# A transformer block's front as one block on 122-query tiles, with folded weights and rows turned by DMA

## What was changed

The three blocks ahead of `moe` become one block, `front`. The host now lays the weights out so that every load is one contiguous row per partition. Attention works on 17 tiles of 122 queries: 128 keys, three before and three after, then hold the whole window, so the second 6-key piece goes, and values are computed for the 128 rows of each key window. The projection to 64 features is multiplied into the query and key weights (`fold`), 1 + `ca` into the weights, and `sa` becomes a bias; `exp(min(x, 0))` becomes `min(exp(x), 1)` on GpSimd. Scores have keys on partitions, so that the weighted values come out feature-major; the sums over keys are a matmul with ones, and their reciprocal is exp(-ln) on ScalarE, as are the norms' roots. Means of the second norm come from the accumulators of the projection's eviction. In 21 steps the front overlaps queries and keys of block s // 4 + 1, scores of tile s, weighted values of s - 1, the projection of s - 3 and the second norm of s - 4 (steps 0 to 11 hold queries and keys). The normed rows are turned by 8 DMA transposes of 128 x 128 for each tile, issued from SyncE behind the stores and loads of rows. The moves of w1 and w2, the squares of the slot embeddings from the fifth tile on, and the gate row `gb` go into `moe`.

```diff
+NA = 17
+NS = 21
+QT = 122
+QTINY = (1e-12 / 32.0) ** 2
...
+                def turn_xn(t):
+                    e.wait_ge(xn_ok, t + 1)
+                    for j in range(DJ):
+                        e.dma_start_transpose(
+                            xn_fm[:, j * N + t * 128:j * N + (t + 1) * 128],
+                            v_at(t, j * 128, (j + 1) * 128)).then_inc(xt_in, 16)
...
+                for t in range(NT):
+                    e.wait_ge(g_ev, G_NO[("p", t, 1)] + 1)
+                    e.dma_start(dr["x2_sp"][t * 128:(t + 1) * 128, :], xr[t % 4][:]
+                                ).then_inc(x2_out[t % 4], 16)
+                    if t + 4 < NT:
+                        e.wait_ge(a_ok, t + 1)
+                        e.wait_ge(sqx_ok, t + 1)
+                        e.wait_ge(x2_out[t % 4], 16 * (t // 4 + 1))
+                        e.dma_start(xr[t % 4][:], dr["x"][(t + 4) * 128:(t + 5) * 128, :]
+                                    ).then_inc(xr_in[t % 4], 16)
+                    if t >= 1:
+                        turn_xn(t - 1)
+                    if t == 13:
+                        e.wait_ge(sc_mm, NA)
+                        for i in range(4):
+                            e.dma_start(se_x[i], dr["slot_embeds"][i * 128:(i + 1) * 128, :]
+                                        ).then_inc(sx_in, 16)
+                turn_xn(NT - 1)
...
+                for h in range(2):
+                    e.dma_start(ca_w[:, h * 4096:(h + 1) * 4096], dr["wmod"][1, h]
+                                ).then_inc(ca_in[h], 16)
+                for h in range(2):
+                    e.dma_start(sa_w[h][:, 0:4096], dr["wmod"][0, h]).then_inc(sa_in[h], 16)
+                for p in range(4):
+                    e.dma_start(wvo[:, p * 2048:(p + 1) * 2048],
+                                dr["wv"][:, p * 2048:(p + 1) * 2048]).then_inc(wv_in[p], 16)
+                for p in range(4):
+                    e.dma_start(wkT[:, p * 2048:(p + 1) * 2048],
+                                dr["wkT"][:, p * 2048:(p + 1) * 2048]).then_inc(wk_in, 16)
+                e.wait_ge(col_mm, 1)
+                for p in range(4):
+                    e.dma_start(wqT[:, p * 2048:(p + 1) * 2048],
+                                dr["wqT"][:, p * 2048:(p + 1) * 2048]).then_inc(wq_in, 16)
+                e.dma_start(cs_w, dr["wmod"][4, 0]).then_inc(cs_in, 16)
+                e.wait_ge(f_mm, 8)
...
+                def phi_min(u):
+                    e.wait_ge(e_ok, u + 1)
+                    e.tensor_scalar(e_t[u % 2], e_t[u % 2], 1.0, 0.0, ALU.min, ALU.max
+                                    ).then_inc(em_ok, 1)
+
+                def add_gab(t):
+                    if t == 0:
+                        e.wait_ge(gab_ok, 1)
+                    e.wait_ge(xr_in[t % 4], 16 * (t // 4 + 5))
+                    e.tensor_tensor(xr[t % 4][:], xr[t % 4][:], gab[:], ALU.add
+                                    ).then_inc(xg_ok, 1)
+
+                def fold_out(j):
+                    e.wait_ge(wo_in, 64)
+                    e.tensor_tensor(wvo[:, j * D:(j + 1) * D], wvo[:, j * D:(j + 1) * D],
+                                    bvga[:], ALU.mult).then_inc(wo_okp, 1)
+
+                def to_xn(t):
+                    e.wait_ge(xs_ok, t + 1)
+                    e.tensor_scalar(v_at(t, 0, D), h_t[t % 2], xs[:, t:t + 1], 1.0,
+                                    ALU.mult, ALU.mult).then_inc(xn_ok, 1)
...
+                def values(i):
+                    e.wait_ge(nf_ok, min(i, NT - 1) + 1)
+                    for half in range(2):
                         if i >= 2:
...
+                            e.wait_ge(v_ev, 2 * i - 3 + half)
                         for j in range(DJ):
...
+                            c = j * N + ks(i)
+                            mm = e.matmul(fb[2 * (i % 2) + half][:, 0:512], xn_fm[:, c:c + 128],
+                                          wvo[:, j * D + half * 512:j * D + half * 512 + 512],
+                                          start=(j == 0), stop=(j == DJ - 1))
+                        mm.then_inc(v_mm, 1)
...
+                def fold(u):
+                    grp, j = u // 8, u % 8
+                    src = wqT if grp else wkT
+                    if j == 0:
+                        e.wait_ge(wq_in if grp else wk_in, 64)
+                    if u >= 2:
+                        e.wait_ge(u_ev, u - 1)
+                    for h in range(H):
+                        c = j * D + h * 128
+                        mm = e.matmul(fb[6 + u % 2][:, h * 64:(h + 1) * 64], src[:, c:c + 128],
+                                      proj_bf[:], start=True, stop=True)
+                    mm.then_inc(f_mm, 1)
...
+                def qk(b, u):
+                    no = G_NO[("qk", b, u)]
+                    if no >= 3:
+                        e.wait_ge(g_ev, no - 2)
+                    for j in range(DJ):
+                        c = (u // 4) * 4096 + j * 512 + (u % 4) * 128
+                        cn = j * N + b * 512
+                        mm = e.matmul(fb[no % 3][:, 0:512], wqk[:, c:c + 128],
+                                      xn_fm[:, cn:cn + 512], start=(j == 0), stop=(j == DJ - 1))
+                    mm.then_inc(g_mm, 1)
...
+                def scores(i):
+                    e.wait_ge(g_ev, G_NO[("qk", (ks(i) + 127) // 512, 7)] + 1)
+                    if i >= 1:
+                        e.wait_ge(sc_ev, i)
+                    for f in range(4):
+                        for par in range(2):
+                            r0 = par * 64
+                            for a, z in q_parts(i):
+                                ca = f * nq(i) + a - qs(i)
+                                cq = f * 1024 + a % 1024
+                                mm = e.matmul(fb[4 + par][:, ca:ca + z - a],
+                                              kphi[r0:r0 + 64, f * N + ks(i):f * N + ks(i) + 128],
+                                              qphi[r0:r0 + 64, cq:cq + z - a],
+                                              start=True, stop=True)
+                    mm.then_inc(sc_mm, 1)
+
+                def denom(i, par):
+                    e.wait_ge(sc_ev, i + 1)
+                    no = X_NO[("z", i, par)]
+                    if no >= 1:
+                        e.wait_ge(x_ev, no)
+                    w = 4 * nq(i)
+                    e.matmul(fb[3][:, 0:w], ones_bf[:], s_sb[i % 2][:, par * w:(par + 1) * w],
+                             start=True, stop=True).then_inc(x_mm, 1)
+
+                def weighted(i):
+                    if i >= 1:
+                        e.wait_ge(o_evf, i)
+                    w = nq(i)
+                    for f in range(4):
+                        for par in range(2):
+                            h = 2 * f + par
+                            c = (par * 4 + f) * w
+                            mm = e.matmul(fb[6 + par][:, f * w:(f + 1) * w],
+                                          v_at(i, h * 128, (h + 1) * 128),
+                                          s_sb[i % 2][:, c:c + w], start=True, stop=True)
+                    mm.then_inc(o_mmf, 1)
...
+                for s in range(NS):
+                    if s < 12:
+                        qk(s // 4 + 1, 2 * (s % 4))
+                        qk(s // 4 + 1, 2 * (s % 4) + 1)
+                    if s < 4:
+                        row_mod(("cs", s), cs_w, cs_in, 16 * (s + 1))
+                    if s < NA:
+                        scores(s)
+                    if 1 <= s <= NA:
+                        denom(s - 1, 0)
+                        weighted(s - 1)
+                    if 3 <= s < 3 + NT:
+                        project(s - 3, 0)
+                    if 1 <= s <= NA:
+                        denom(s - 1, 1)
+                    if 3 <= s < 3 + NT:
+                        project(s - 3, 1)
+
+            @blk.vector
+            def _(e):
...
+                for s in range(NS):
+                    t1, t2 = s - 4, s - 5
+                    if 0 <= t1 < NT:
+                        e.wait_ge(g_ev, G_NO[("p", t1, 1)] + 1)
+                        e.tensor_scalar(m2[:, t1:t1 + 1], psum2[:, 2 * t1:2 * t1 + 1],
+                                        psum2[:, 2 * t1 + 1:2 * t1 + 2], 1.0 / D,
+                                        ALU.add, ALU.mult).then_inc(m2_ok, 1)
+                    if t2 >= 0:
+                        e.wait_ge(sqh_ok, t2 + 1)
+                        e.tensor_scalar(qh[:, t2:t2 + 1], qh[:, t2:t2 + 1], QTINY, None, ALU.max
+                                        ).then_inc(mx_ok, 1)
+                    if 0 <= t1 < NT:
+                        e.wait_ge(m2_ok, t1 + 1)
+                        e.scalar_tensor_tensor(a_t, xr[t1 % 4][:], m2[:, t1:t1 + 1], cbr[:],
+                                               ALU.subtract, ALU.mult).then_inc(a_ok, 1)
+                        e.wait_ge(sqx_ok, t1 + 1)
+                        e.scalar_tensor_tensor(nv[:, t1:t1 + 1], m2[:, t1:t1 + 1],
```

(158 more changed lines are left out.)

1309 lines of the change are left out of this document (603 added, 706 removed).

## The computation

```python
mod = (_silu(L0_c) @ L0_wmod).reshape(L0_c.shape[0], 6, 1, -1)
sa, ca, ga, sb, cb, gb = (mod[:, 0], mod[:, 1], mod[:, 2], mod[:, 3], mod[:, 4], mod[:, 5])
ga = (2 * (ga >= 0) - 1) * jnp.maximum(jnp.abs(ga), 0.25)    # gb likewise
h = _layernorm(x, axis=-1) * (1 + ca) + sa
x = x + ga * attn(h)
h = _layernorm(x, axis=-1) * (1 + cb) + sb
x = x + gb * ffn(h)

def attn(x):      # q, k, v = split(x @ w_qkv), 8 heads of 128
    q_phi = elu(q @ proj) + 1                  # 128 -> 64 features; k_phi likewise
    s = einsum('bhnf,bhnwf->bhnw', q_phi, k_w)     # k_w: keys at n-3 .. n+3, zero outside
    out = einsum('bhnw,bhnwd->bhnd', s, v_w) / (s.sum(-1) + 1e-08)
    return out @ w_out + b_out

def ffn(x):       # rms_norm(t, g) = t / max(|t|, 1e-12) * 32 * g
    xn, se = rms_norm(x, gamma_x), rms_norm(slot_embeds, gamma_slot)
    logits = einsum('bsd,etd->bset', xn, se)
    slots = einsum('bsd,bset->betd', xn, softmax(logits, axis=1))
    processed = gelu(slots @ w1) @ w2
    return softmax over all 4096 slots of logits, times processed
```

## The kernel as it stood

| what | before |
|---|---|
| time, median of 3 (lowest to highest) | 2679.32 us (2674.63 to 2887.61) |
| time of the profiled execution | 2675.06 us |
| its span, slowest core (fastest core) | 2673.5 us (2642.8) |
| TensorE busy | 2183.7 us, 82% |
| VectorE busy | 984.0 us, 37% |
| ScalarE busy | 554.8 us, 21% |
| GpSimd busy | 141.8 us, 5% |
| mean granted TensorE clock, slowest core | 0.867 |
| read from and written to HBM | 198.70 MB, 80.74 MB |

### Its profile

How to read it: one execution, slowest core, us unless ns; L and a number is a source line. 1 busy time by engine, 2 the same in 40 slices (tenths; PEclk the granted TensorE clock), 3 DMA queues, 4 the chain that set the end, 5 groups by cost and what they waited for, 6 DMA issues and landing times.

```text
span 2673.5 us, 27201 instructions; the slowest of 8 cores (2642.8 to 2673.5 us)
## 1 busy us (share of the span) xinstructions
PE 2183.7 (82%) x10296; PEld 1004.5 (38%) x10296; DVE 984.0 (37%) x1509; ACT 554.8 (21%) x893; POOL 141.8 (5%) x257
## 2 busy tenths in 40 slices
PE   3331667788656663999999999999999999999998
PEld 0131223333322221444444444444444444444443
DVE  0256233444333676655656400100000000015995
ACT  0011012222220222433333220211202112031231
POOL 5200001101000000000000000000000000000000
PEclk8555787767755776999999999999999999999999
DMA  9512316444432232452332420000000000144771
GB/s 130 78 55 61 47 25 117 78 89 88 94 63 48 79 95 71 134 173 95 113 108 95 158 95 32 5 28 9 24 32 5 28 9 24 35 155 134 251 244 63
DMA packets 98251, 218.26 MB, mean 82 GB/s; under 512 B 23623, under 2 KB 64839, under 8 KB 90062
## 3 DMA queue, kind: packets, MB, share of 16 engines
q0 software_dynamic: 51280, 92.31, 17.4%
q1 hardware_dynamic: 46846, 124.23, 13.9%
HBM read 198.70 MB, written 80.74 MB: 105 GB/s over the span
## 4 chain that ended last, share of the span: by engine, by line
PE 57%; DMA 1%; DVE 1%; issue 0%; SPq 0%; DVEq 0%; ACT 0%; POOL 0%; POOLq 0%; ACTq 0%
PE bank L1062 17%; PE bank L1083 17%; PE bank L1020 8%; PE bank L1043 8%; PE bank L1119 7%; PE bank L1032 1%; DMA xn_tm<-L_sp 1%; DVE z_sl L1234 1%; DMA reg_h<-se_t 0%; PE bank L1100 0%; SPq L973 0%; PE bank L1129 0%; DVE reg_a L1198 0%; DVE xn_tm L1227 0%; DVE nmx L1176 0%
## 5 line engine op out<-in xcount | busy, mean ns | idle before, releaser
L1340 ACT ACTIVATE reg_h<-bank 128x512 bf16<-128x512 f32 x256 | 152.7, 597 | 706.5 <-PE bank L1062 706.5
L1219 DVE TENSOR_TENSOR reg_e<-bank,gb_rep 128x512 bf16<-128x512 f32 x56 | 36.1, 686 | 690.3 <-PE bank L1083 690.3
L1020 PE MATMUL bank<-xn_fm,reg_h 128*128 128x512 bf16 x1024 | 228.5, 382 | 13.4 <-DVE reg_h L1170 13.4
L1083 PE MATMUL bank<-reg_a,reg_h 128*128 128x512 bf16 x1024 | 226.2, 379 | 0.0
L1083 PE MATMUL bank<-xn_tm,reg_h 128*128 128x512 bf16 x1024 | 226.2, 379 | 0.0
L1043 PE MATMUL bank<-reg_a,xn_tm 128*128 128x512 bf16 x1024 | 225.7, 379 | 0.5 <-DVE reg_s L1208 0.5
L1062 PE MATMUL bank<-reg_s,reg_f 128*128 128x512 bf16 x1024 | 222.6, 379 | 0.2 <-DVE reg_s L1208 0.2
L1062 PE MATMUL bank<-reg_s,xn_fm 128*128 128x512 bf16 x1024 | 222.5, 379 | 0.0
L1020 PEld LDWEIGHTS bank<-xn_fm,reg_h 128*128 128x128 bf16 x1024 | 100.5, 98 | 135.1 <-issue 16.9
L1062 PEld LDWEIGHTS bank<-reg_s,xn_fm 128*128 128x128 bf16 x1024 | 100.4, 98 | 121.0 <-issue 0.6
L1083 PEld LDWEIGHTS bank<-reg_a,reg_h 128*128 128x128 bf16 x1024 | 100.2, 98 | 120.8
(11 more groups left out here) (192 smaller groups left out, 2384.3 us busy)
## 6 DMA issues: line engine op xcount, KB each, us to landing
L_sp<-reg_h SPq DMA_DIRECT2D x32, 1024.0 KB, 4.0
xn_tm<-L_sp SPq DMA_DIRECT2D x20, 1024.0 KB, 14.4
se_st<-slot_embeds POOLq DMA_DIRECT2D x32, 512.0 KB, 5.1
w_bf<-w POOLq DMA_DIRECT2D x32, 512.0 KB, 7.4
wsl<-wmod POOLq DMA_DIRECT2D x96, 128.0 KB, 7.2
xst<-x SPq DMA_DIRECT2D x16, 512.0 KB, 3.8
xrs<-x SPq DMA_DIRECT2D x16, 512.0 KB, 4.3
x_sp<-x2b POOLq DMA_DIRECT2D x16, 512.0 KB, 5.0
```

The source lines that it names most:

```text
L1020: mm = e.matmul(bank[nb][:, 0:512], se_g[(i // 4) % 2][:, c:c + 128], xn_fm[:, j * N + nb * 512:j * N + (nb + 1) * 512], start=(j == 0), s ...
L1083: mm = e.matmul(bank[4 + 2 * (t % 2) + half][:, 0:512], reg_h[:, hc * 512 + st * 128:hc * 512 + (st + 1) * 128], w2_at(hc, half), start=(h ...
L1340: e.activation(reg_h[:, hc * 512:(hc + 1) * 512], bank[u % 4][:, 0:512], AF.Gelu).then_inc(h_act, 1)
```

## Measured

Faster: a run takes 22.8% less time than it did.

The changed kernel takes 2065.43 us (median of 10 runs, lowest 2062.71) against 2678.33 us of the kernel before in the same rounds: ratio 0.7716, 95% interval [0.7707, 0.7725], so 613 us less. The ratio goes by the executions in which neither half of the chip ran at a lowered clock, so it differs slightly from the quotient of the medians. The profiled execution has a span of 2062.1 us on its slowest core. TensorE is busy for 1832.2 us (89%), VectorE 742.8, ScalarE 550.9, GpSimd 151.9.

The account below looks back on a forecast made before the run. The prediction took serial hand-overs, not any engine's work, to bound the old kernel ahead of the logits. Front 575 us shorter, rest 5 us longer: 2,679 - 575 + 5 = 2,109, forecast as 2,110 us, range 2,020 to 2,230.

Parts of the forecast that it names:

- everything ahead of the logits: The new front before the logits: about 490 us, by estimate 500, in place of 1,074.5, saving 575 us.
- the start: Loads ahead of the values: 6 MB of weights and 1.5 MB of rows at 129 GB/s, with the columns 75 us.
- the values: Seventeen value tiles of 16 matmuls with transposes, at a clock near 0.7: 6.5 us each, 110 us.
- the first block of queries and keys with its gate rows: Work between the values and the 21 steps: 30 us.
- the 21 steps: Hand-overs link the engines into a loop: 13.5 us for 12 steps with queries and keys, 10.5 for nine others, 257 us.
- rounding up: The front's total of about 490 us was taken as 500 by estimate.
- the tail: End of the front, for the last rows and their transposes: 15 us.
- The transposes: 128 DMA transposes, eight per tile on SyncE: at up to 1.5 us each they hide in a 13.5 us step.
- The rest of the kernel: From the logits on, work moved beneath them and the gate matmuls add 5 us.
- The rival in which each DMA transpose takes 9 us: Transposes take 72 us a tile, the front 1,410 us, the kernel about 3,020 us; chance of slower 0.02.

## Afterwards

### Why the prediction was right, and where its steps missed

It forecast 2,110 us, with a range from 2,020 to 2,230, and 2065.4 us came. That the sum came out so near is in part luck, since its errors cancel. Of the 500 us put for everything ahead of the logits, 443.8 came: 7 us less for the start, 35 for the values, 13 for the first block of queries and keys with its gate rows (17.3 us), 42 for the 21 steps (215.5 us) and 13 that had been added in rounding up, but 53 us more for the tail.

**Main cause.** The kernel is 613 us faster since everything ahead of the logits takes 443.8 us in place of 1,074.5 (span of one execution each), less 19 us that the rest got longer. In that front TensorE's busy time fell from 596.6 to 247.0 us and its idle time from 478 to 197 us. This was forecast as 575 us for the front, and the reason given, that the old front is bound by serial hand-overs, holds in part: less work counts beside it. The 631 us are two stretches, less 12 us by which the values between them got longer.

- Ahead of the values, 225 us. Before, twelve half rows of modulation (to 110.5 us), gate and column work (to 150 us), sixteen norms of 6.9 us each, one after another, and a wait of 32.5 us for the value weights stood in line. Now the values start after four half rows and the value weights, at 68.1 us, and the norms pass beneath them. That is read from the two traces. With nothing but the modulation weights in 12 contiguous loads the kernel before got only 8 us shorter. So the form of the loads, in the old order and with two buffers, is a small part; that the rest is the order and the amount ahead of the values is argued from the traces and not shown by a run.
- From the queries and keys to the logits, 418 us (719.0 to 300.8). TensorE's busy time fell by 295 us (457.1 to 162.5), nearly all of it in two places: narrow attention matmuls 207.1 to 33.0 us, and queries, keys and projection 178.4 to 56.1 us. Its idle time fell by 124 us (261.9 to 138.3). Two runs show that less work without the new order brings little, and that the order matters. With the six-key pieces taken out of the kernel before, 97 us less of TensorE's busy time gave 29 us; the rest became waits. And in the new front (with TensorE turning the rows), waiting at once for the eviction of each unit of queries or keys, each tile's scores and each half of the projection lost 165 us, 2168.7 us against 2003.8, with the same operations. A front in the new order with the old matmuls was not run, so how the rest of the 418 us divides between fewer matmuls, fewer hand-overs and the better clock stays open.

**The start** was put at 75 us, from 7.5 MB at the 129 GB/s of the kernel before; it is 68.1 us at 180 GB/s. That is 12.2 MB in all, more than the 7.5 MB that were counted: a higher rate met more bytes, and the term came out near by luck.

**The values** were put at 6.5 us a tile, 110 us, with a clock of 0.7. They took 74.9 us, 4.4 us a tile: the clock stood at 1.00, with TensorE busy for 71.6 of the 74.9 us. Taking over a clock from the parts of the old front that wait was the mistake, 35 us; in the old values, where TensorE was busy for 61.3 of 62.5 us, it was 0.96 already.

**The steps** were put at 13.5 us for the twelve with queries and keys and at 10.5 for the nine others, by a loop of hand-overs among the engines. The twelve took 10.7 us in the mean. The first four hold the gate rows and wait 15.1 us for their weights; the seventh to the eleventh take 9.7 to 10.0 us, and in 9.7 us TensorE is busy for 8.3 and VectorE for 8.0. So the loop that was put at 13.5 us did not bind, with or without the transposes. The nine others took 9.7 us in the mean and 6.5 without the transposes. It was the late loads of rows that held them, a matter that the prediction did not have: TensorE waited 16.9 us at once for one tile, and about 9 us of that go with one store that landed 9 us late while two loads of slot embeddings were in flight.

**The transposes** on SyncE's queue were said to hide in a step of 13.5 us if each took up to 1.5 us, with a tail of 15 us. They take 1.25 us each, and do not hide. That is the step that failed: the price was inside the bound, but the bound was drawn with a step that proved to be 9.7 us, and without the store's landing for which the same queue waits, so that a round on SyncE is 13.6 us. The tail was 68 us. With the transposes left out the kernel took 1988.6 us and the tail 16.1, with them on TensorE it took 2003.8 us, and with the wait for the store put behind them, nothing else, 2047.1 us. So the DMA transposes cost the change 62 us against the same front with TensorE's.

**The rest of the kernel** was put at 5 us more; it is 19. Between the first logits and the long run of dispatch matmuls TensorE needs 468.5 us in place of 454.2: 3.6 us for the gate's 16 matmuls, 8.4 us of waits for ScalarE's copies out of PSUM, and small ones; the last 5 us lie behind it and were not followed.

The rival in which each DMA transpose takes 9 us and the kernel gets slower, about 3,020 us, did not come: each held SyncE for 1.25 us.

### What to carry to other kernels

Price an in-order issuing queue like an engine: add up what it issues and what it waits for in a round, and compare that with the step that the engines will reach once they are freed, not with the old one or a cautious one. Removing work from a stage that waits buys a part of it (29 of 97 us here); rearrange the order so that no result is waited for directly, and the same operations gain what the waits and the lowered clock took (165 us here). Where small transfers hold a queue that others wait for, see whether an engine has room for their work: turning 16 tiles cost the kernel 15 us with TensorE and ScalarE, and 77 us from SyncE.

### What the runs showed of the hardware

- A DMA transpose of 128 x 128 bf16 within SBUF holds SyncE for 1.25 us and lands 2.3 us after its issue (median of 128); eight of them with a store and a load of 512 KB each in flight took 11.2 us in the mean, up to 13.2. That was not expected of 32 KB.
- A store of 512 KB landed 2.8 us after its issue in the median, and after 11.9 us when two loads of 1 MB each were in flight from another queue and the DMA engines were 88 to 91% busy.
- The granted clock follows the waits: the same matmuls had 0.86 with their hand-overs overlapped and 0.72 with them exposed, and were busy for 52 us more. In the values, with TensorE busy for 96% of the time, it was 1.00, 68 us after the start.
